# Four edits in three phases of one kernel: narrower products in attention, waits by chunk, a second buffer, loops written out

## The chip, the cores and the metric

The kernel runs on one core of a Trainium2 chip. The metric is the device time of one execution in microseconds (us): 3097.94 before, the median of three runs (3097.66 to 3098.14).

## The reference, cut to what matters

Input x is (32, 128, 512) fp32: 32 sequences of 128 tokens.

```python
x = x + attn(cond(x))          # cond: gates, four decaying traces, out = (soma*gate) @ Wout.T, layer norm
x = x + ffn(cond2(x))          # cond2: adapter per language and layer norm; ffn: 8 experts, top 2, capacity 512
# in attn, per batch and head (16 heads, 64 wide):
phi_q, phi_k = relu(q @ RF), relu(k @ RF)
kv    = einsum('bhnr,bhnd->bhrd', phi_k, v)
k_sum = phi_k.sum(axis=2)
out   = einsum('bhnr,bhrd->bhnd', phi_q, kv) / (einsum('bhnr,bhr->bhn', phi_q, k_sum)[..., None] + 1e-6)
# in cond: gate = sigmoid(temporal @ Wtemp.T + btemp)
```

## The kernel before

Each fp32 factor is split into a high and a low fp16 half, and a product is three fp16 passes (high x high, high x low, low x high; `PASSES`, `three_passes` L80). Three phases follow each other, each with its own buffers and semaphores. Every engine runs its own list of instructions in the order written; what holds them together are counters (`wait`, L64) that an instruction raises when it ends.

**Conditioning** (`cond_phase`) takes 8 trips of 4 sequences (512 tokens), written out. Near the end of trip i TensorE does four `y_transpose`, then the second gate, `gate2_chunk` L505: four output tiles e of 4 chunks x 3 passes, 12 products each. Its input ct_h is made chunk by chunk: VectorE adds (L795), ScalarE writes the high half (L659), VectorE the low half (L799, counter temp_lo). The first tile waits for all four chunks. Then comes `front` of trip i+2, absent in trips 6 and 7, and `out_block` L514, whose first block waits for all four chunks of the product (L810, prod_lo).

**Attention** (`attention_phase`) takes 32 slots, one per sequence b of trip g. In a slot TensorE does k and v for slot n (`k_or_v`, four groups), the kv products (L1317) and `attend` (L1334) for slot n-1, and the output and the adapter for slots n-1 and n-2, the routing for slot n-3. Heads go in pairs: one kv product is 128 x 128 with 130 moving columns (two heads and their sums of k), of which two of four blocks are wanted; six ScalarE copies (L1484) and six VectorE operations (L1557) bring those blocks, 64 partitions at a time, into a kv whose other blocks are zero. `attend` then multiplies 128 x 128 by 132 columns. 8 pairs x 3 passes are 24 products each. In the first slot of a trip the q of all four sequences is made (`q_block` L1305, 96 products), which needs a_ct of all four. SP loads, per slot: a_ct[b] (L1262) after v_mm of the trip before, then xr[b] (L1265) after xo_done of block b of the trip before; xo is made on POOL (L1715), two slots after its sequence. SP's list is in order, so the load of a_ct[3] stands behind the wait on xo_done of block 2. Trip 0 is written out, trips 1 to 7 are a hardware loop, the three tail slots written out.

**Experts** (`expert_phase`) take 16 passes p, two (k = 0, 1) for each of 8 experts, each of 8 pairs j of hidden chunks. A pair is seven half-size products of Strassen's kind (L1997, 42 matmuls of 256 columns), and the second layer of the pair before (L2041, 24 of 512 columns). VectorE makes the sums c11, c12 (L2159, L2162), c22 (L2170), which the fourth product waits for, and the halves of h (L2129, L2131); beside them, in the order of `vector_pass` L2144, the results of the last pass (`y_evacuate`, pairs 0 and 1), the weights of the next expert or the rest of this one (`pair_at` L1853 says which pair of weights is made in which pair), and the inputs of the next pass (pairs 5 to 7). In even passes (k = 0) weights are made in pairs 0 to 4, in odd ones in pairs 2 to 4; in pass 0 in pairs 0 to 6. Passes 1 to 14 are a loop of two passes (`run` L1843).

## Time and profile before

| | |
|---|---|
| median of three runs | 3097.94 us |
| the profiled execution: its own time | 3094.6 us |
| its span, first to last instruction | 3092.5 us |
| TensorE (PE) busy | 2907.5 us, 94% |
| VectorE (DVE), ScalarE (ACT), GpSimd (POOL) busy | 62%, 40%, 28% |
| conditioning, attention, experts, about | 0 to 775, 775 to 1745, 1745 to 3092 us |
| mean granted TensorE clock | 0.978 of 2.4 GHz |

A busy share says how full an engine is, not whether it holds the others up; for that the profile has waits (who waited for whom), a timeline and windows. PEld is the weight load of a product, which runs beside the products of others. Ends of TensorE's records are modelled.

### The profile page before, as it was taken

To read this page: it belongs to the slowest core of one execution; us is meant where nothing else is said; L and a number is where in the kernel's file an instruction comes from. 1 tells how busy PE (TensorE), PEld (TensorE's weight loads), DVE (VectorE), ACT (ScalarE), POOL (GpSimd) and SP (SyncE) were. 2 spreads that over 40 slices of the span, in tenths; PEclk is the share of its full clock that TensorE was granted. 3 is DMA by queue.
4 is the path that set the end of the run, shared out by engine and by line. 5 is a ranking of instruction groups with operands and counts; after the bars stand their busy time and mean duration, and the time that the engine had idled before them with its cause. 6 is when DMAs were issued, how large, how long until landed. Compare 5 with 4: busy or idle time off the path is not lost. (4 is left out here: it accounts for less than half of the span.)

```text
span 3092.5 us, 50880 instructions
## 1 busy us (share of the span) xinstructions
PE 2907.5 (94%) x18388; PEld 1729.8 (56%) x18388; DVE 1917.0 (62%) x4287; ACT 1228.2 (40%) x2451; POOL 854.8 (28%) x1028
## 2 busy tenths in 40 slices
PE   6999999986999999999999499999999999999998
PEld 3444544443555555555555266666666666666665
DVE  6555665554556557557557576767676767676763
ACT  5343334433433333333333254444454445444442
POOL 2444443332224334334334301111111111111100
PEclk9999999998999999999999699999999999999999
DMA  4000100000423223222222332323231323222311
GB/s 165 28 15 40 42 36 33 14 14 31 178 78 97 70 79 98 68 78 98 68 78 81 101 109 66 93 67 94 69 86 46 93 66 86 62 78 69 88 36 14
DMA packets 72406, 217.87 MB, mean 70 GB/s; under 512 B 14048, under 2 KB 14896, under 8 KB 67472
## 3 DMA queue, kind: packets, MB, share of 16 engines
q1 hardware_dynamic: 36240, 124.62, 11.3%
q0 software_dynamic: 26752, 73.83, 9.9%
q10 hardware_dynamic: 9216, 16.78, 1.4%
q8 instruction: 125, 2.05, 0.3%
q14 instruction: 73, 0.60, 0.1%
HBM read 175.30 MB, written 42.34 MB: 70 GB/s over the span
## 5 line engine op out<-in xcount | busy, mean ns | idle before, releaser
L2041 PE MATMUL e_bank<-e_w,e_hh 128*128 128x512 f16 x3072 | 725.7, 379 | 2.8 <-DVE e_ys L2141 2.4
L1997 PE MATMUL e_bank<-e_xs,e_w 128*128 128x256 f16 x5376 | 655.1, 274 | 25.6 <-DVE e_pre L2170 11.6
L1997 PEld LDWEIGHTS e_bank<-e_xs,e_w 128*128 128x128 f16 x5376 | 526.1, 98 | 162.9 <-issue 15.4
L2041 PEld LDWEIGHTS e_bank<-e_w,e_hh 128*128 128x128 f16 x3072 | 299.6, 98 | 286.3 <-issue 4.3
L881 POOL TENSOR_TENSOR c_acc<-c_acc,c_lagged 128x448 f32<-128x448 f32 (+6 forms) x224 | 171.3, 765 | 118.6 <-DVE c_lagged L777 103.4
L2129 DVE CAST e_hh<-e_hf 128x512 f16<-128x512 f32 x256 | 109.4, 427 | 148.7 <-ACT e_hf L2099 100.0
L86 PE MATMUL a_bank<-a_ct,a_wq 128*128 128x512 f16 x768 | 177.1, 395 | 11.4 <-DMA a_ct<-cond_t 10.9
L2131 DVE TENSOR_TENSOR e_hh<-e_hf,e_hh 128x512 f16<-128x512 f32 x256 | 177.3, 693 | 8.8
L2185 POOL TENSOR_TENSOR e_dummy<-e_dummy 128x1 f32<-128x1 f32 x84 | 49.1, 584 | 468.0 <-DVE e_ys L2141 466.6
L86 PE MATMUL a_bank<-a_wk,a_ct 128*128 128x512 f16 x768 | 176.1, 379 | 0.0
L86 PE MATMUL a_bank<-a_wv,a_ct 128*128 128x512 f16 x768 | 175.9, 379 | 0.0
L86 PE MATMUL a_bank<-a_wo,a_ot 128*128 128x512 f16 x768 | 171.0, 379 | 1.3 <-DVE a_ot L1628 1.3
L1921 DVE SCALAR_TENSOR_TENSOR e_w<-e_stage,e_w 128x512 f16<-128x512 f32 (+1 forms) x256 | 148.2, 620 | 11.9 <-ACT e_w L1911 11.9
L1723 POOL TENSOR_TENSOR a_rstd<-a_var_e,a_half_pow 128x1 f32<-128x1 f32 x32 | 28.9, 903 | 454.7 <-DVE a_var_e L1641 454.7
L2207 POOL DMA_INDIRECT out_dram<-e_ys,e_give x64 | 101.8, 1591 | 151.7 <-DVE e_ys L2141 135.4
L2089 ACT ACTIVATE e_p<-e_bank 128x256 f32<-128x256 f32 x128 | 49.0, 383 | 233.0 <-PE e_bank L1997 233.0
L2193 POOL COPY e_take<-e_slot_sb 128x4 int32 (+1 forms) x16 | 4.5, 279 | 482.8 <-PE e_bank L1989 479.4
L86 PEld LDWEIGHTS a_bank<-a_ct,a_wq 128*128 128x128 f16 x768 | 76.9, 101 | 108.8 <-issue 24.7
L86 PEld LDWEIGHTS a_bank<-a_wo,a_ot 128*128 128x128 f16 x768 | 75.0, 98 | 91.9 <-DVE a_ot L1628 1.4
L1619 DVE SCALAR_TENSOR_TENSOR a_phq<-a_bank,a_phq 128x512 f16<-128x512 f32 x64 | 44.2, 691 | 130.9 <-ACT a_phq L1501 130.9
L2112 ACT ACTIVATE e_hf<-e_pre 128x256 f32<-128x256 f32 x128 | 53.4, 417 | 178.4 <-DVE e_pre L2170 178.4
L86 PEld LDWEIGHTS a_bank<-a_wk,a_ct 128*128 128x128 f16 x768 | 75.0, 98 | 83.5
(280 smaller groups left out, 5125.8 us busy)
## 6 DMA issues: line engine op xcount, KB each, us to landing
e_stage<-in_experts_dram SPq DMA_DIRECT2D x128, 512.0 KB, 4.2
c_xt_in<-in_x_t_dram SPq DMA_DIRECT2D x8, 1024.0 KB, 7.6
c_x_in<-in_x_dram SPq DMA_DIRECT2D x8, 1024.0 KB, 5.1
cond_t<-c_prod_h SPq DMA_DIRECT2D x8, 1024.0 KB, 3.8
a_ct<-cond_t SPq DMA_DIRECT2D x32, 256.0 KB, 3.6
a_xr<-in_x_dram SPq DMA_DIRECT2D x32, 256.0 KB, 3.4
out_dram<-a_xo ACTq DMA_DIRECT2D x32, 256.0 KB, 2.0
tokens<-a_y ACTq DMA_DIRECT2D x32, 256.0 KB, 2.0
```

Of the source, the lines that this page charges most:

```text
L86: last = pe.matmul(out, lhs(a), rhs(b), start=(i == 0), stop=(i == n - 1))
L881: pool.tensor_tensor(late, late, blocks(lagged[:, LAG_AT[j]:LAG_AT[j] + LAG_SIZE[j]], L - j), ALU.add).then_inc(sum_done.sem, 1)
L1619: dve.scalar_tensor_tensor(phq[:, i, 1, :], bank[i % 2][:], 0.0, phq[:, i, 0, :], ALU.max, ALU.subtract).then_inc(q_lo.sem, 1)
L1921: return dve.scalar_tensor_tensor(dst_lo, src, WS, dst_hi, ALU.mult, ALU.subtract)
L1997: last = pe.matmul(out, w1[:, j, a, c, w, :], xs[:, k, b, c, x, :], start=(start and n == 0), stop=(n == 5), skip_group_check=not start)
L2041: last = pe.matmul(bank[4 + q][:], hh[:, f % 4, a, q * P:q * P + P], w2[:, f, w, :], start=(f == 0 and i == 0), stop=(f == FC - 1 and i == 2))
L2089: act.activation(p1[:], chain, ACT.Copy).then_inc(p1_copied.sem, 1)
L2112: act.activation(hf[:, 1, H:E], pre[:, 1, H:E], ACT.Gelu_apprx_tanh, scale=1.0 / WS).then_inc(gelu_22.sem, 1)
L2129: dve.tensor_copy(hh[:, f % 4, 0, :], hf[:, odd, :]).then_inc(h_hi.sem, 1)
L2131: dve.tensor_tensor(hh[:, f % 4, 1, :], hf[:, odd, :], hh[:, f % 4, 0, :], ALU.subtract).then_inc(h_lo.sem, 1)
L2185: pool.tensor_tensor(dummy[:, n:n + 1], dummy[:, 15:16], dummy[:, 15:16], ALU.add)
L2207: pool.indirect_dma_start(out=out, out_offset=bass.IndirectOffsetOnAxis(give[:, k, q:q + 1], 0), in_=ys[:, q, :], in_offset=None, bounds_c ...
```

## The change

In conditioning, `gate2_chunk` and `out_block` ask for their input chunk by chunk. In attention, a kv product is one head (64 weight columns, 65 moving columns), the even head of a pair into PSUM partitions 0 to 63, the odd into 64 to 127; the copies out are two of 260 columns on all partitions; `attend` has one head per product, 64 contraction rows, even heads on rows 0 to 63 into bank 2, odd ones on rows 64 to 127 into bank 3, head pair 7 into bank 4, shifted by one step so that the two never write the same bank at once (counter shared_mm). a_ct has two buffers, so its load waits for v_mm of two trips ago. kv needs no zeros any more; the weights staged in it get a buffer of their own. The loops over g, over the passes and over the experts are written out. `pair_at` makes, in even passes, the five weight pairs in pairs 0, 2, 3, 4, 5 instead of 0 to 4.

```diff
--- before.py
+++ after.py
@@ -505,25 +505,31 @@
         def gate2_chunk(pe, i, e):
...
-            if e == 0:
-                wait(pe, temp_lo, i, CH)
...
-            three_passes(pe, dense[e % 2][:], [(lambda h, c=c: wtemp[:, c, h, cols(e)], lambda h, c=c: ct_h[:, c, h, :])
-                                               for c in range(CH)]).then_inc(gate2_mm.sem, 1)
+            for c in range(CH):
+                if e == 0:
+                    wait(pe, temp_lo, i, c + 1)
+                for a, w in PASSES:
+                    last = pe.matmul(dense[e % 2][:], wtemp[:, c, a, cols(e)], ct_h[:, c, w, :],
+                                     start=(c == 0 and (a, w) == PASSES[0]), stop=(c == CH - 1 and (a, w) == PASSES[-1]))
+            last.then_inc(gate2_mm.sem, 1)
...
         def out_block(pe, i, b):
-            if b == 0:
-                wait(pe, prod_lo, i, CH)
-                if i == 0:
-                    pe.wait_ge(w_lo.sem, 6)
+            if b == 0 and i == 0:
+                pe.wait_ge(w_lo.sem, 6)
...
-            three_passes(pe, (dense + states)[b][:], [(lambda h, e=e: prod_h[:, e, h, cols(b)], lambda h, e=e: wout[:, e, h, :])
-                                                      for e in range(CH)]).then_inc(out_mm.sem, 1)
+            for e in range(CH):
+                if b == 0:
+                    wait(pe, prod_lo, i, e + 1)
+                for a, w in PASSES:
+                    last = pe.matmul((dense + states)[b][:], prod_h[:, e, a, cols(b)], wout[:, e, w, :],
+                                     start=(e == 0 and (a, w) == PASSES[0]), stop=(e == CH - 1 and (a, w) == PASSES[-1]))
+            last.then_inc(out_mm.sem, 1)
@@ -1031,11 +1037,12 @@
...
-        ct = sb("ct", [P, G, CH, 2, P], F16)
+        ct = sb("ct", [P, 2, G, CH, 2, P], F16)
...
-        kv = sb("kv", [P, 2, 2, 16, 66], F16)
+        kv = sb("kv", [P, 2, 2, HP, 66], F16)
+        v_stage = sb("v_stage", [P, 4 * E])
@@ -1083,11 +1090,10 @@
...
-        kv_flat = kv[:].bitcast(F32).rearrange("p a h n c -> p (a h n c)")
...
-                  (Wv, wv, 0, arow_flat), (WqT, wq, 4, ot_flat), (Wv, wv, 1, kv_flat),
+                  (Wv, wv, 0, arow_flat), (WqT, wq, 4, ot_flat), (Wv, wv, 1, v_stage[:]),
@@ -1187,8 +1193,6 @@
...
-            pool.wait_ge(fold_lo.sem, 24)
-            pool.memset(kv[:], 0.0).then_inc(z0.sem, 1)
@@ -1212,7 +1216,7 @@
         def all_set(eng):
...
-            eng.wait_ge(z0.sem, 11)
+            eng.wait_ge(z0.sem, 10)
@@ -1221,16 +1225,17 @@
...
-        ct_in, x_in = ([sem(f"{k}{i}", 1, 16) for i in range(G)] for k in ("ct_in", "x_in"))
+        x_in = [sem(f"x_in{i}", 1, 16) for i in range(G)]
+        ct_in = [[sem(f"ct_in{k}{i}", 1, 16) for i in range(G)] for k in range(2)]
...
-        kv_mm, o_mm, o_tr, att_mm = sem("kv_mm", G), sem("o_mm", G), sem("o_tr", G), sem("att_mm", G)
+        kv_mm, shared_mm, o_mm, o_tr, att_mm = sem("kv_mm", G), sem("shared_mm", G), sem("o_mm", G), sem("o_tr", G), sem("att_mm", G)
...
@@ -1249,19 +1254,23 @@
         def four(ap):
...
-        def pairs(q, width):
-            n = min(3, HP - 3 * q)
-            return n, bank[2 + q][:, 0:n * width]
+        def by_pair(ap):
+            return ap.rearrange("p (h a) -> p h a", a=2)
+        def attended(ab):
+            n, w = by_pair(nrm[:, ab, :]), o[:, ab, :].rearrange("p (h a c) -> p h a c", a=2, c=64)
+            return ((bank[2][:, 0:7 * 65], n[:, 0:7, 0], w[:, 0:7, 0, :]), (bank[3][:, 0:7 * 65], n[:, 0:7, 1], w[:, 0:7, 1, :]),
+                    (bank[4][:, 0:2 * 65], n[:, 7, :], w[:, 7, :, :]))
...
         def sync_slot(sp, g, b, heavy):
...
-                prev = earlier(g, b, G)
-                if prev:
-                    wait(sp, v_mm, prev[0], 2 * b + 2)
-                sp.dma_start(ct[:, b], cond_t[g][:, b]).then_inc(ct_in[b].sem, 16)
-                if prev:
-                    wait(sp, xo_done, prev[0], b + 1)
+                if g >= 2:
+                    wait(sp, v_mm, g - 2, 2 * b + 2)
+                sp.dma_start(ct[:, g % 2, b], cond_t[g][:, b]).then_inc(ct_in[g % 2][b].sem, 16)
+                if g >= 1:
+                    wait(sp, xo_done, g - 1, b + 1)
@@ -1286,7 +1295,7 @@
...
-                wait(pe, ct_in[b], g, 1)
+                wait(pe, ct_in[g % 2][b], g // 2, 1)
@@ -1299,19 +1308,19 @@
...
-            three_passes(pe, bank[i % 2][:], [(lambda h, c=c: ct[:, b, c, h, :], lambda h, c=c: w[:, c, h, half])
+            three_passes(pe, bank[i % 2][:], [(lambda h, c=c: ct[:, g % 2, b, c, h, :], lambda h, c=c: w[:, c, h, half])
...
         def q_block(pe, g, i):
...
-                wait(pe, ct_in[b], g, 1)
+                wait(pe, ct_in[g % 2][b], g // 2, 1)
...
-            three_passes(pe, bank[i % 2][:], [(lambda h, c=c: wq[:, c, h, i * P:i * P + P], lambda h, c=c: ct[:, :, c, h, :])
+            three_passes(pe, bank[i % 2][:], [(lambda h, c=c: wq[:, c, h, i * P:i * P + P], lambda h, c=c: ct[:, g % 2, :, c, h, :])
@@ -1325,21 +1334,29 @@
...
-                out = bank[2 + h // 3][:, (h % 3) * 130:(h % 3) * 130 + 130]
-                for i, (a, w) in enumerate(PASSES):
-                    last = pe.matmul(out, phk[:, b % 2, a, h * P:h * P + P], v_h[:, b % 2, w, 2 * h:2 * h + 2, :],
-                                     start=(i == 0), stop=(i == 2))
+                for i, (x, w) in enumerate(PASSES):
+                    for a in range(2):
+                        n = 2 * h + a
+                        last = pe.matmul(bank[2 + h // 4][64 * a:64 * a + 64, (h % 4) * 65:(h % 4) * 65 + 65],
+                                         phk[:, b % 2, x, 64 * n:64 * n + 64], v_h[:, b % 2, w, n, :],
+                                         start=(i == 0), stop=(i == 2))
...
         def attend(pe, t):
...
-            wait(pe, kv_lo, g, 6 * b + 6)
+            wait(pe, kv_lo, g, 2 * b + 2)
...
-            for h in range(HP):
-                out = bank[2 + h // 3][:, (h % 3) * 132:(h % 3) * 132 + 132]
-                for i, (a, w) in enumerate(PASSES):
-                    last = pe.matmul(out, phq[:, h, a, b * P:b * P + P], kv[:, b % 2, w, 2 * h:2 * h + 2, :],
-                                     start=(i == 0), stop=(i == 2))
+            for h0, h1 in zip((7, *range(7)), range(HP)):
+                if h1 == 7:
+                    wait(pe, shared_mm, g, b + 1)
+                for i, (x, w) in enumerate(PASSES):
+                    for a, h in ((0, h0), (1, h1)):
+                        out = bank[4][:, 65 * a:65 * a + 65] if h == 7 else bank[2 + a][:, 65 * h:65 * h + 65]
+                        rows = slice(64 * a, 64 * a + 64)
+                        last = pe.matmul(out, phq[rows, h, x, b * P:b * P + P], kv[rows, b % 2, w, h, 0:65],
+                                         start=(i == 0), stop=(i == 2))
+                        if (a, h, i) == (0, 7, 2):
+                            last.then_inc(shared_mm.sem, 1)
@@ -1476,13 +1493,9 @@
...
-                for q in range(3):
-                    n, src = pairs(q, 130)
-                    src = src.rearrange("p (n a c) -> p n a c", n=n, a=2)
-                    dst = kv[:, A[1] % 2, 0].rearrange("p (n a) c -> p n a c", a=2)[:, 3 * q:3 * q + n]
-                    for a in range(2):
-                        act.activation(dst[64 * a:64 * a + 64, :, a, 0:65], src[64 * a:64 * a + 64, :, a, :],
-                                       ACT.Copy, scale=1.0 / 16).then_inc(kv_hi.sem, 1)
+                for q in range(2):
+                    act.activation(kv[:, A[1] % 2, 0, 4 * q:4 * q + 4, 0:65], bank[2 + q][:, 0:260].rearrange("p (h c) -> p h c", c=65),
+                                   ACT.Copy, scale=1.0 / 16).then_inc(kv_hi.sem, 1)
@@ -1547,34 +1560,25 @@
...
-                for q in range(3):
-                    n, src = pairs(q, 130)
-                    src = src.rearrange("p (n a c) -> p n a c", n=n, a=2)
-                    halves = [kv[:, A[1] % 2, h].rearrange("p (n a) c -> p n a c", a=2)[:, 3 * q:3 * q + n] for h in range(2)]
-                    for a in range(2):
-                        rows = slice(64 * a, 64 * a + 64)
-                        wait(dve, kv_hi, A[0], 6 * A[1] + 2 * q + a + 1)
-                        dve.scalar_tensor_tensor(halves[1][rows, :, a, 0:65], src[rows, :, a, :], 1.0 / 16,
-                                                 halves[0][rows, :, a, 0:65], ALU.mult, ALU.subtract).then_inc(kv_lo.sem, 1)
+                for q in range(2):
+                    high, low = (kv[:, A[1] % 2, half, 4 * q:4 * q + 4, 0:65] for half in range(2))
+                    wait(dve, kv_hi, A[0], 2 * A[1] + q + 1)
+                    dve.scalar_tensor_tensor(low, bank[2 + q][:, 0:260].rearrange("p (h c) -> p h c", c=65), 1.0 / 16, high,
+                                             ALU.mult, ALU.subtract).then_inc(kv_lo.sem, 1)
...
-                for q in range(3):
-                    n, src = pairs(q, 132)
-                    last = dve.tensor_scalar(nrm[:, ab, 6 * q:6 * q + 2 * n], src.rearrange("p (h c) -> p h c", c=66)[:, :, 64],
-                                             16e-6, None, ALU.add)
+                for src, norm, _ in attended(ab):
+                    last = dve.tensor_scalar(norm, src.rearrange("p (h c) -> p h c", c=65)[:, :, 64], 16e-6, None, ALU.add)
...
-                for q in range(3):
-                    n, src = pairs(q, 132)
-                    last = dve.tensor_tensor(o[:, ab, 6 * q * 64:(6 * q + 2 * n) * 64].rearrange("p (h c) -> p h c", c=64),
-                                             src.rearrange("p (h c) -> p h c", c=66)[:, :, 0:64],
-                                             repeated(nrm[:, ab, 6 * q:6 * q + 2 * n], 2, 64), ALU.mult)
+                for src, norm, dst in attended(ab):
+                    last = dve.tensor_tensor(dst, src.rearrange("p (h c) -> p h c", c=65)[:, :, 0:64], repeated(norm, 2, 64), ALU.mult)
@@ -1739,7 +1743,7 @@
...
-            with eng.Fori(1, TRIPS) as g:
+            for g in range(1, TRIPS):
@@ -1841,11 +1845,8 @@
...
         def run(eng, one):
-            one(eng, 0, 0, 0)
-            with eng.Fori(1, EXPERTS) as t:
-                one(eng, 2 * t - 1, t - 1, 1)
-                one(eng, 2 * t, t, 0)
-            one(eng, PASSES_ALL - 1, EXPERTS - 1, 1)
+            for p in range(PASSES_ALL):
+                one(eng, p, p // 2, p % 2)
@@ -1857,7 +1858,8 @@
...
-            return (e, j + 3, (p - 1, 2 * j + 8)) if j < 5 else None
+            i = {0: 3, 2: 4, 3: 5, 4: 6, 5: 7}.get(j)
+            return (e, i, (p - 1, 2 * i + 2)) if i else None
@@ -2220,8 +2222,7 @@
...
             def _(sp):
...
-                load_expert(sp, 0)
-                with sp.Fori(1, EXPERTS) as e:
+                for e in range(EXPERTS):
```

## Rows read from the trace of the kernel before

**Rows 1.** Waits of TensorE: us in total, times, longest; whole run.

```profile
PE a_bank L1341 <- DVE a_kv L1557: 17.9, 31, 3.1
PE c_bank L86 <- DVE c_ct_h L799: 16.3, 7, 3.3
...
PE e_bank L1997 <- DVE e_pre L2170: 11.6, 10, 3.9
...
PE e_bank L1997 <- issue: 8.2, 6, 1.5
PE c_bank L86 <- DVE c_prod_h L810: 5.8, 2, 2.9
```

**Rows 2.** Timeline of TensorE (start, us, line, tiles, count, idle before): short and narrow products.

```profile
343.09 1.06 PE L483 MATMUL c_bank<-c_state_w,c_decay_out 128*32 128x512 f32 x8
344.09 1.47 PE L395 MATMUL c_bank<-c_x_h,c_wg 128*128 128x512 f16 x6
...
406.57 0.97 PE L374 MATMUL c_bank<-c_wn,c_h 128*128 128x32 f32 x8
407.38 10.52 PE L86 MATMUL c_bank<-c_wout,c_prod_h 128*128 128x512 f16 x48
...
884.22 0.17 PE L1409 MATMUL a_bank<-a_hit_h,a_before 128*128 128x16 f16 x1
884.25 0.17 PE L1410 MATMUL a_bank<-a_seen,a_ones 128*128 128x16 f16 x1
884.28 0.38 PE L86 MATMUL a_bank<-a_wv,a_ct 128*128 128x512 f16 x1
```

**Rows 3.** Timeline of all engines, conditioning, before the second gate of trip 4.

```profile
472.80 0.68 DVE L799 TENSOR_TENSOR c_ct_h<-c_acc,c_ct_h 128x512 f16<-128x512 f32 x1
...
473.29 0.60 PE L502 MATMUL c_bank<-c_cst,c_y_sb 128*128 128x128 f32 x4
...
474.54 1.47 DVE L799 TENSOR_TENSOR c_ct_h<-c_acc,c_ct_h 128x512 f16<-128x512 f32 x2
...
476.06 12.16 PE L86 MATMUL c_bank<-c_ct_h,c_wtemp 128*128 128x512 f16 x48 [2.17 <-DVE c_ct_h L799]
```

**Rows 4.** Windows around two second gates: busy us by engine, then the granted clock.

```profile
386.50:394.50 8.00, 5.83 (x30) 2.73 (x29) 3.88 (x5) 5.19 (x6) 4.07 (x1) 1.00 0.00 0
473.50:481.50 8.00, 5.83 (x22) 2.31 (x21) 2.28 (x4) 5.08 (x6) 4.07 (x1) 0.79 0.01 2
```

**Rows 5.** Timeline of one attention slot: kv products, copies, attend.

```profile
894.63 1.53 PE L1330 MATMUL a_bank<-a_v_h,a_phk 128*128 128x130 f16 x24
...
897.14 2.00 ACT L1484 ACTIVATE a_kv<-a_bank 64x195 f16<-64x195 f32 x6
...
897.89 2.17 DVE L1557 SCALAR_TENSOR_TENSOR a_kv<-a_bank,a_kv 64x195 f16<-64x195 f32 x6
...
900.12 1.56 PE L1341 MATMUL a_bank<-a_kv,a_phq 128*128 128x132 f16 x24 [0.48 <-DVE a_kv L1557]
```

**Rows 6.** The source line of attend: duration of one record, ns, min/median/max.

```profile
L1341 PE MATMUL a_bank<-a_kv,a_phq x768: 217/221/320, 834.5 to 1710.1; 128*128 128x132 f16 x192
```

**Rows 7.** Timelines of POOL, SP and TensorE before the q block of trip 1.

```profile
898.96 1.27 POOL L1715 TENSOR_TENSOR a_xo<-a_xr,a_bias_rows 128x512 f32<-128x512 f32 x1
...
900.97 0.33 SPq L1262 DMA_DIRECT2D a_ct<-cond_t  x1
...
904.77 22.58 PE L86 MATMUL a_bank<-a_ct,a_wq 128*128 128x512 f16 x96 [1.58 <-DMA a_ct<-cond_t]
```

**Rows 8.** TensorE in experts: pass 4 pair 1; pass 0 pair 5; jump before pass 5.

```profile
2112.65 2.76 PE L2041 MATMUL e_bank<-e_w,e_hh 128*128 128x512 f16 x12 [0.34 <-DVE e_ys L2141]
...
2118.22 0.83 PE L1997 MATMUL e_bank<-e_xs,e_w 128*128 128x256 f16 x6 [0.86 <-DVE e_pre L2170]
...
1833.03 0.83 PE L1997 MATMUL e_bank<-e_xs,e_w 128*128 128x256 f16 x6 [0.58 <-DVE e_pre L2170]
...
2182.23 3.45 PE L1997 MATMUL e_bank<-e_xs,e_w 128*128 128x256 f16 x30 [1.55 <-issue]
```

More of the change, by code:

```diff
@@ L1228, in attention_phase @@
         q_mm, k_mm, v_mm = sem("q_mm", HP), sem("k_mm", 2 * G), sem("v_mm", 2 * G)
-        kv_mm, o_mm, o_tr, att_mm = sem("kv_mm", G), sem("o_mm", G), sem("o_tr", G), sem("att_mm", G)
+        kv_mm, shared_mm, o_mm, o_tr, att_mm = sem("kv_mm", G), sem("shared_mm", G), sem("o_mm", G), sem("o_tr", G), sem("att_mm", G)
         x1_tr, h_mm, ad_mm, y_tr, route_mm, count_mm = (sem(k, G) for k in ("x1_tr", "h_mm", "ad_mm", "y_tr", "route_mm", "count_mm"))
-        q_hi, k_hi, v_hi, kv_hi, o_hi = sem("q_hi", HP), sem("k_hi", 2 * G), sem("v_hi", 2 * G), sem("kv_hi", 6 * G), sem("o_hi", 2 * G)
+        q_hi, k_hi, v_hi, kv_hi, o_hi = sem("q_hi", HP), sem("k_hi", 2 * G), sem("v_hi", 2 * G), sem("kv_hi", 2 * G), sem("o_hi", 2 * G)
         x1_hi, h_done, y_copied, exp_done, aw_hi = (sem(k, G) for k in ("x1_hi", "h_done", "y_copied", "exp_done", "aw_hi"))
-        q_lo, k_lo, v_lo, kv_lo, o_lo = sem("q_lo", HP), sem("k_lo", 2 * G), sem("v_lo", 2 * G), sem("kv_lo", 6 * G), sem("o_lo", 2 * G)
+        q_lo, k_lo, v_lo, kv_lo, o_lo = sem("q_lo", HP), sem("k_lo", 2 * G), sem("v_lo", 2 * G), sem("kv_lo", 2 * G), sem("o_lo", 2 * G)
         nrm_add, nrm_inv, o_done, x1_done, x1_lo, h_hi, h_lo = (sem(k, G) for k in ("nrm_add", "nrm_inv", "o_done", "x1_done", "x1_lo", "h_hi", "h_lo"))
```

## Prediction

> **What bounds the kernel now.** I read the waits by engine first, then the timeline of the stretches they name. TensorE is busy nearly all of the span in all three phases, so a saving is worth what it takes off TensorE's own line, and an idle of another engine is worth nothing. The waits of TensorE [rows 1] name the places that the diff touches: 16.3 us for the low halves of the temporal result before the second gate (seven trips; the eighth has one like it), 5.8 us for the low halves of the product before the output (the last two trips), 17.9 us for a_kv before `attend` (31 slots), and in the experts 11.6 us for e_pre and 8.2 us of "issue" at six jumps back of the loop. The a_ct load before the q block comes to it in seven trips. One reading rule holds for all: a 512-column product is drawn 0.38 us long, but the next one starts 0.216 us after it (884.28 and 407.38 in [rows 2]: 48 in 10.52 us, (10.52 - 0.38)/47); so an idle of x behind such products costs x + 0.16 us.
>
> **Conditioning, waits by chunk.** Now the twelve products of the first gate tile wait for the fourth chunk. In [rows 3] the last four transposes end at 473.89 as drawn, some 0.16 earlier on TensorE's own line (473.73); the first chunk is long ready, the second at 473.48 (472.80 + 0.68), the third and fourth about 475.3 and at 476.01 (L799 x2), and TensorE starts at 476.06. After the change the nine products of chunks 0 to 2 lie before 476.06: the third may start at about 475.3, the fourth starts when the block starts today. Worth 9 x 0.216 = 1.94 us. I take it for eight trips; the last is like it. The output block has the same shape in the last two trips only (in the others the front of trip i+2 covers the wait), 1.94 us each. Ten times 1.94 is 19.4 us. What is late next is the sigmoid of gate tile 0, which stands behind ScalarE's x copy and table load and which tile 2 needs 24 products, 5.2 us, after the start; I count nothing for it, a bound is a few tenths per trip.
>
> The clock comes with it. Over the 8 us around the start of this block the granted clock is 1.00 in one trip and 0.79 in the other [rows 4], between its levels 2.4 and 1.2 GHz; 0.79 is what seven of the eight gate blocks show, and the last output block too, each time just after the idle. The price is read from 48 products at either level: 12.16 [rows 3] against 10.52 us [rows 2], 1.64 us. With 2.2 us of idle cut to about 0.3, I count six of the dips as gone (trips 0, 1, 2, 4, 5, 6; the last trip keeps idle places of its own): 9.8 us. Bounds: 0 and 8 x 1.64 = 13.1. Conditioning: 29.2 us.
>
> **Attention, per slot.** The 24 kv products start 0.057 us apart ((1.53 - 0.22)/23, [rows 5, 6]), 1.37 us; the 24 of `attend` 0.058 apart, 1.40 us. Three parts.
>
> The a_kv wait: six ScalarE copies take 2.00 us, six VectorE operations follow to 900.06, and TensorE idles 0.48 [rows 5]. One of 195 columns takes some 0.33 to 0.36 (2.00/6, 2.17/6), so one of 260 somewhat over 0.4; with two of each the chain ends near 897.14 + 0.85 + 0.5 = 898.5, and TensorE's line gets there only at 900.12 - 0.64 = 899.48. The wait goes: 0.48 + 0.16 = 0.64 us. Next in line is nothing before `attend`: phi q is long done.
>
> `attend` in row halves: 48 products of 64 rows and 65 columns, alternating between two halves of the array. No row shows row halves. Nearest is L483 [rows 2]: four column quarters, two records of 512 fp32 columns each, and the next full product starts 1.00 us after the first of the eight. In turn, even at the 0.216 of an fp16 product, they would be 1.73: the quarters ran together. So 24 rounds. One round is the stream, half of 0.058, 0.029, or the start-to-start floor seen for 16 columns, 0.03 (884.22 to 884.25, [rows 2]); 0.031 taken, 0.74 us. A change of tiling costs between 0 and 0.28 us ((1.00 - 2 x 0.216)/2, all of it charged to the two changes around L483); I take 0.1, low, since fp32 columns will be slower than fp16 ones, and two changes per group: 0.94 us, a gain of 0.46. Bounds: 0.74 (gain 0.66) and everything in turn, 48 x (0.030 + 0.031) + 0.2 = 3.13 (loss 1.73).
>
> kv in column halves: 48 products, 64 weight columns each. The stream would again be 0.031, but the weight loads may be longer. Eight fp32 products of only 32 columns [rows 2] start 0.101 apart ((407.38 - 406.57)/8): that is the load of 128 columns, so 64 columns are 0.051. The full-width fp16 load of 884.22 fits into 0.03. A half-width load is neither; I take 0.051, since it is not the kind that the 0.03 row shows: 24 x 0.051 + 0.2 = 1.42, a loss of 0.05. Bounds: 0.74 (gain 0.63) and 48 x (0.051 + 0.031) + 0.2 = 4.14 (loss 2.77).
>
> The Trainium skill (TensorEngine Tiling (Array Packing), Key Properties and Restrictions) speaks against this part twice: a change of tiling mode drains the engine, and column tiling switches fast weight load off. By it the kv products would gain nothing and the two entries and exits per slot would cost; the trace leaves at most 0.28 us per change at L483, and no row shows an fp16 load of a half.
>
> A slot gains 0.64 + 0.46 - 0.05 = 1.05 us. That holds for 24 slots (three of the first trip, three of each of seven): 25.2 us. The first slot of the tail, where the whole kv chain is exposed, gains about 1.2 of the chain and 0.4 of the products, 1.6 us. The added `shared_mm` wait stands before the last head: it asks for a product issued some 37 records earlier, 37 x 0.031/2 = 0.6 us, and only TensorE's later work is queued behind it: 0. The 66th column, the memset of kv and its wait lie in the setup, beside TensorE's folds: 0.
>
> **The second ct buffer: nothing.** The q block waits for block 3 of ct. In SP's queue that load stands behind the wait on xo_done of block 2 of the trip before, for the xr load. In [rows 7] POOL ends L1715 at 900.22, SP issues xr and then ct at 900.97, and TensorE starts at 904.77, 3.8 later. The v_mm wait that goes asked for a product of the slot before, older than the xo_done that SP had just waited for. So the load stays where it is, hung on POOL's chain, which is hung on the slot before; whatever a q slot's kv and `attend` save is waited away again, and its idle grows from 1.58 to some 2.3. I give 0.3 us of 0 to 1.05 to each of the seven for one POOL operation (L1686) and register steps on SP that the written-out loop lacks: 2.1 us. Its clock dips stay. Attention: 28.9 us.
>
> **Experts.** In even passes VectorE has two evacuations and a weight pair both in pair 0 and in pair 1; pair 1 then idles TensorE by 0.34 and 0.86 us [rows 8], 1.20 + 2 x 0.16 = 1.52. Without weights in pair 1 four sums and five low halves leave VectorE there, far more than the lateness. Seven passes: 10.6 us. But pair 7 of the weights now meets x_first_sums in pair 5. Pass 0 does just that today: 0.58 us idle before the fourth product [rows 8], 0.74 us. Seven times: -5.2 us. (Its weights are needed two pairs later, so the wait for e_w behind it doesn't come.) Bounds: nothing, and twice that.
>
> Loops written out: six jumps back cost 8.2 us of "issue" (one of them, 1.55, stands in the timeline, [rows 1, 8]) + 6 x 0.16 = 9.2 us, all gone. In attention TensorE has no "issue" wait at the jumps, so nothing there. POOL's dummies are off the path. Experts: 14.6 us.
>
> **Sum.** 29.2 + 28.9 + 14.6 = 72.7 us. The profiled run took 3094.6 us, so 3021.9 in its terms; the median of the three runs is 3.3 us above it, so 3025.2, and I forecast 3025.
>
> **Rivals.**
> - *Half-width loads are as cheap as the full ones* (for it: the 0.03 row): kv 0.94 instead of 1.42, 25 slots, -12 us: 3013. 0.17.
> - *The two halves load one after the other*, the multiplication still hidden: kv 48 x 0.051 + 0.2 = 2.65, `attend` 1.64, 1.93 us per slot worse than forecast, 25 slots, +48: 3073. Against it: L483's quarters. 0.10.
> - *Slower: nothing overlaps in the halves.* Place: kv and `attend`, each product behind its own load: 4.14 + 3.13 against 1.37 + 1.40 now, +4.5, less 0.64, 3.9 us per slot; 25 slots 96 us, and 2.0 in the seven q slots beyond their slack, 14. Against 29.2 + 14.6 + 2 of gains: +65, 3163. It decides from about 4.9 us for the two groups together. 0.04.
> - *The clock dips stay* in conditioning though the idle is gone: +9.8, 3035. 0.09.
> - *The ct wait does go*: 7 x (1.58 + 0.16 + 0.75 + 1.64) = 29: 2996. Against: the order in SP's queue. 0.04.
> - *Written-out code stalls the sequencers now and then*: one 1.7 us stall in each of 21 written-out trips and pass pairs, +36: 3061. Against: conditioning is written out and shows none. 0.06.
>
> The forecast has 0.50. The range, 2998 to 3062, holds all but the halves in turn, the slower case and the vanished ct wait. Faster by over 0.2% (about 6 us, what a measurement tells from no change): 0.95; slower 0.04; same 0.01.
>
> **What would show it.** The second gate starts some 2 us earlier relative to the last transposes, with the clock at 1.00; a slot is some 1.05 us shorter; `attend` has no a_kv wait; the kv group lasts about 1.4 and `attend` about 0.95; the q block still waits for a_ct, longer than now; even passes have no idle before the fourth product of pair 1 and some 0.6 us of it in pair 5; no 1.5 us gap between pass pairs. A slot that is less than 0.4 us shorter, or a kv group above 2 us, would make the forecast wrong.

## The result, and the profile after

The changed kernel takes 3020.6 us (median of four runs), the kernel before 3097.8 in the same session: ratio 0.975, 95% interval 0.973 to 0.977. The profiled execution took 3020.3 us, 74.3 less than the one of before; the prediction's sum was 72.7, the forecast 3025. The parts of that sum did not all come out: in attention two errors of 9.3 and 11.8 us had opposite signs, and that the total is so close is luck.

Starts of the same products in the two traces divide the gain by phase. The first kv group of attention starts at 798.70 instead of 830.28 us, the last `attend` at 1649.62 instead of 1707.88, pass 0 of the experts at 1708.0 instead of 1768.1, the span ends at 3018.5 instead of 3092.5. So conditioning gave 31.6 us, attention 26.7, the passage to the experts 1.9 and the experts 13.9. The passage holds the last `attend` group, to the next product 0.84 instead of 2.38 us, but a short dip of the clock lay in it before, and the usual 1.40 us make it 0.6. The rest can't be credited to the change: from the last `attend` to pass 0 the thirteen traces of this document take 58.1 to 63.2 us, though no edit but that of `attend` touches this stretch.

The waits of TensorE (us in total, times, longest), to be held against [rows 1]. One more row of before belongs to them:

```profile
PE a_bank L86 <- DMA a_ct<-cond_t: 10.9, 7, 1.7
```

After:

```profile
PE a_bank L86 <- DMA a_ct<-cond_t: 21.9, 7, 4.0
...
PE e_bank L1999 <- DVE e_pre L2172: 9.7, 10, 3.9
...
PE a_bank L1356 <- DVE a_kv L1566: 1.6, 1, 1.6
PE c_bank L530 <- DVE c_prod_h L816: 1.6, 2, 0.8
PE e_bank L2043 <- DVE e_ys L2143: 1.3, 7, 0.2
...
PE c_bank L513 <- DVE c_ct_h L805: 0.8, 3, 0.4
```

Of the five waits of [rows 1] "issue" is gone, a_kv is left once instead of 31 times, c_ct_h went from 16.3 to 0.8 us and c_prod_h from 5.8 to 1.6; e_pre lost little (11.6 to 9.7), since most of it only moved to another pair. The a_ct wait doubled, in the same seven trips.

**Conditioning.** The timeline before the second gate of trip 4 (start, us, engine, line, idle before), to be held against [rows 3]:

```profile
458.13 0.60 PE L502 MATMUL c_bank<-c_cst,c_y_sb 128*128 128x128 f32 x4
...
459.86 0.60 PE L502 MATMUL c_bank<-c_cst,c_y_sb 128*128 128x128 f32 x4
...
460.30 1.94 PE L513 MATMUL c_bank<-c_ct_h,c_wtemp 128*128 128x512 f16 x7
460.50 0.69 DVE L801 TENSOR_TENSOR c_acc<-c_bank,c_acc 128x512 f32<-128x512 f32 x1 [0.44 <-PE c_bank L502]
461.11 1.47 DVE L805 TENSOR_TENSOR c_ct_h<-c_acc,c_ct_h 128x512 f16<-128x512 f32 x2
```

The products start right behind the last transposes, while VectorE still works on the last two chunks. From the record before it to its first product a gate block had 2.45 us, now 0.11; inside, its 48 products spread over 10.55 us from first to last, where 10.15 is the pace without idle. So 2.34 - 0.40 = 1.94 us per block. The last gate block and the two output blocks that waited before come to the same 1.94 us, the clock aside, by 3.06 to 3.10 us of idle gone and products spread wider by 1.11 to 1.16. Windows around the gates of trips 3 and 4, busy us by engine, then the granted clock, to be held against [rows 4]:

```profile
371.00:379.00 8.00, 7.91 (x41) 3.81 (x40) 4.36 (x7) 5.16 (x7) 0.21 (x1) 1.00 0.00 0
456.00:464.00 8.00, 7.91 (x41) 3.84 (x40) 4.30 (x7) 5.22 (x7) 0.27 (x1) 1.00 0.01 2
```

TensorE is busy 7.91 of 8 us in both (5.83 before) and the clock is 1.00 in both.

**Attention slot**, to be held against [rows 5]; the last row is the source line of kv, duration of one record in ns, min/median/max:

```profile
858.71 0.95 PE L1340 MATMUL a_bank<-a_v_h,a_phk 128*64 128x65 f16 x48
...
860.78 0.67 ACT L1497 ACTIVATE a_kv<-a_bank 128x260 f16<-128x260 f32 x2
...
861.52 0.76 DVE L1566 SCALAR_TENSOR_TENSOR a_kv<-a_bank,a_kv 128x260 f16<-128x260 f32 x2
...
863.21 0.91 PE L1356 MATMUL a_bank<-a_kv,a_phq 64*128 64x65 f16 x48
```

```profile
L1340 PE MATMUL a_bank<-a_v_h,a_phk x1536: 191/195/218, 798.7 to 1646.8; 128*64 128x65 f16 x192
```

A row's length is not its cost: one record is drawn 195 ns long, but 48 of them, drawn 0.95 us together, follow each other at (0.95 - 0.195)/47 = 0.016 us. The a_kv chain is ready at 862.28, 0.93 us before `attend`. A slot that has no q block takes 21.50 us from kv to kv instead of 22.93.

**The q block of trip 1**, in the rows of POOL, SP and TensorE, to be held against [rows 7], with the clock of its window:

```profile
862.79 1.27 POOL L1719 TENSOR_TENSOR a_xo<-a_xr,a_bias_rows 128x512 f32<-128x512 f32 x1
...
864.09 0.33 SPq L1274 DMA_DIRECT2D a_xr<-in_x_dram  x1
...
864.47 0.85 SPq L1271 DMA_DIRECT2D a_ct<-cond_t  x1
...
869.09 23.62 PE L86 MATMUL a_bank<-a_ct,a_wq 128*128 128x512 f16 x96 [3.34 <-DMA a_ct<-cond_t]
```

```profile
869.00:875.00 6.00, 5.91 (x15) 2.14 (x16) 0.00 (x0) 0.60 (x1) 0.00 (x0) 0.53 0.00 0
875.00:892.00 17.00, 17.00 (x81) 7.74 (x79) 4.84 (x7) 3.58 (x6) 0.00 (x0) 1.00 0.00 1
```

POOL, SP's xr, SP's ct and the q block stand in the same order as before, only the idle is twice as long, and over the first 6 us of the block the mean clock is 0.53, almost all of it at the lower level (0.50). A slot with the q block takes 48.2 us in the mean instead of 46.8.

**Experts.** TensorE in pass 2, around pairs 1 and 5, to be held against [rows 8]:

```profile
1884.76 3.33 PE L1999 MATMUL e_bank<-e_xs,e_w 128*128 128x256 f16 x29
1888.28 2.76 PE L2043 MATMUL e_bank<-e_w,e_hh 128*128 128x512 f16 x12 [0.19 <-DVE e_ys L2143]
1890.88 0.82 PE L1999 MATMUL e_bank<-e_xs,e_w 128*128 128x256 f16 x6
...
1932.34 1.46 PE L2043 MATMUL e_bank<-e_w,e_hh 128*128 128x512 f16 x6
1934.39 0.83 PE L1999 MATMUL e_bank<-e_xs,e_w 128*128 128x256 f16 x6 [0.59 <-DVE e_pre L2172]
```

Of pair 1's two idle places the e_pre one is gone, the e_ys one is 0.19 instead of 0.34, and pair 5 has a new one, 0.59. In the table of experiment 5, pairs are timed from the first L1999 product of one to that of the next.

### The profile page after: what moved, and what is told of

Read it like the earlier page. It is cut to its first block and busy times, and to the rows that moved or that the text cites. A ratio compares the mean times of both kernels' runs of the same rounds, so it can differ in the third digit from the quotient of the medians.

```text
span 3018.5 us, 50557 instructions
## 1 busy us (share of the span) xinstructions
PE 2872.6 (95%) x19924; PEld 1690.2 (56%) x19924; DVE 1881.7 (62%) x4159; ACT 1189.4 (39%) x2323; POOL 811.6 (27%) x887
## 3 DMA queue, kind: packets, MB, share of 16 engines
q1 hardware_dynamic: 36240, 124.62, 11.7%
## 5 line engine op out<-in xcount | busy, mean ns | idle before, releaser
L1999 PE MATMUL e_bank<-e_xs,e_w 128*128 128x256 f16 x5376 | 653.8, 274 | 15.1 <-DVE e_pre L2172 9.7
L1999 PEld LDWEIGHTS e_bank<-e_xs,e_w 128*128 128x128 f16 x5376 | 526.7, 98 | 149.7 <-DVE e_pre L2172 10.2
L86 PE MATMUL a_bank<-a_ct,a_wq 128*128 128x512 f16 x768 | 185.9, 408 | 22.4 <-DMA a_ct<-cond_t 21.9
L1482 ACT ACTIVATE a_phk<-a_bank 128x512 f16<-128x512 f32 x64 | 38.2, 597 | 228.5 <-PE a_bank L86 228.5
L1542 DVE SCALAR_TENSOR_TENSOR a_phk<-a_bank,a_phk 128x512 f16<-128x512 f32 x64 | 44.2, 691 | 127.2 <-ACT a_phk L1482 127.2
```

Source lines behind the costliest of these rows:

```text
L86: last = pe.matmul(out, lhs(a), rhs(b), start=(i == 0), stop=(i == n - 1))
L1542: dve.scalar_tensor_tensor(phk[:, b % 2, 1, part], bank[i][:], 0.0, phk[:, b % 2, 0, part], ALU.max, ALU.subtract).then_inc(k_lo.sem, 1)
L1999: last = pe.matmul(out, w1[:, j, a, c, w, :], xs[:, k, b, c, x, :], start=(start and n == 0), stop=(n == 5), skip_group_check=not start)
```

## Experiments

Times are medians beside the kernel before on the same chip; "changed" is the changed kernel, 3020.6 us.

| kernel | us | against before |
|---|---|---|
| ct loads ahead of xr | 2980.9 | 0.963 [0.962, 0.965] |
| one ct buffer | 3020.6 | 0.977 [0.975, 0.978] |
| conditioning part alone | 3061.4 | 0.990 [0.988, 0.991] |
| halves in turn, 24 and 24 | 3049.8 | 0.986 [0.984, 0.987] |
| halves alternating every 3 | 3022.7 | 0.976 [0.975, 0.978] |
| halves every 6 (kv), 12 (attend) | 3034.7, one run | |
| x sums later in pair 5 | 3018.6, one run | |
| evacuations earlier | 3019.7, one run | |
| weight pairs as before | 3023.0 | 0.977 [0.975, 0.979] |
| loops in registers, one ct buffer | 3032.8 | 0.980 [0.979, 0.982] |
| three of the moves together | 2974.5 | 0.961 [0.960, 0.962] |

**1. The conditioning part alone.** The kernel before with `gate2_chunk` and `out_block` of the diff, nothing else:

```diff
-            if e == 0:
-                wait(pe, temp_lo, i, CH)
+            for c in range(CH):
+                if e == 0:
+                    wait(pe, temp_lo, i, c + 1)
...
-            if b == 0:
-                wait(pe, prod_lo, i, CH)
+            for e in range(CH):
+                if b == 0:
+                    wait(pe, prod_lo, i, e + 1)
```

> The kernel before with the waits by chunk in conditioning alone (second gate and output block). Theory (idle goes and the clock dips with it): ten blocks gain 1.94 us each, 19.4, and seven of the eight short clock dips of the phase go at 1.65 us, 11.6: 31 us, 3064 us, the first kv group at 799 instead of 830 us. Rival 1 (the clock has a share of its own that the attention edits changed): 19.4 us only, 3075. Rival 2 (part of the 31.6 us seen came through the other edits): less than 25 us gained.

32.9 us by the medians (3094.4 to 3061.4); in its trace the first kv group starts at 799.94 us, 30.3 earlier than before, and c_ct_h and c_prod_h wait 0.8 and 1.6 us as in the changed kernel; the a_kv, e_pre and "issue" waits stay as they were before (18.0, 11.7, 8.1 us). Its trace has one short dip of the clock more in this phase than that of the changed kernel, two of the eight instead of one. The theory holds: the phase's gain belongs to this part, with the clock.

**2. ct loads ahead of the xr loads.** The dependency is untouched; SP's queue is in another order.

```diff
-                if g >= 2:
-                    wait(sp, v_mm, g - 2, 2 * b + 2)
-                sp.dma_start(ct[:, g % 2, b], cond_t[g][:, b])...
+                for n in (b,) if g == 0 else range(G) if b == 0 else ():
+                    if g >= 2:
+                        wait(sp, v_mm, g - 2, 2 * n + 2)
+                    sp.dma_start(ct[:, g % 2, n], cond_t[g][:, n])...
                 if g >= 1:
                     wait(sp, xo_done, g - 1, b + 1)
```

> The changed kernel, but SP issues the four ct loads of a trip together, ahead of the trip's first xr load, so they no longer stand behind the waits on xo_done (the second ct buffer allows it). Theory (SP's order is what makes the q block wait, and the idle is what lowers the clock): the wait for a_ct, 21.9 us in seven trips, goes; the q block starts about 0.2 us instead of 3.4 us after the record before it, and its 96 products take 20.7 us at clock 1.00 instead of 23.4, so 5.9 us per trip, 41 us in all, 2979 us. Rival 1 (the clock falls there by itself): only the 22 us of waiting go and 7 dips of 1.65 us or more stay, 2990 to 2998. Rival 2 (something else is ready just as late, POOL's chain or the phi k low half): at most a few us gained, 3015 to 3020.

2980.9, 40 us under the changed kernel. SP now issues the four loads of trip 1 together, from 767.25 us, where the xr loads begin at 821.05. The q block stands right behind the fp32 products of L1418, with no idle, and the window over it is at clock 1.00:

```profile
767.25 2.59 SPq L1272 DMA_DIRECT2D a_ct<-cond_t  x4
...
865.13 0.84 PE L86 MATMUL a_bank<-a_x1t,a_aw 128*128 128x128 f16 x12
865.81 1.01 PE L1418 MATMUL a_bank<-a_wr,a_yt 128*128 128x8 f32 x8
866.67 0.59 PE L86 MATMUL a_bank<-a_ct,a_wq 128*128 128x512 f16 x2
```

```profile
866.00:890.00 24.00, 24.00 (x117) 11.28 (x117) 8.97 (x28) 5.50 (x11) 0.37 (x1) 1.00 0.05 16
```

The seven q blocks now start 0.11 us after the record before them (3.4 in the mean in the changed kernel) and last 20.72 us (23.4). A trip takes 106.72 instead of 112.6 us. Both rivals fall: the order in SP's queue caused the wait, and the clock went with the idle.

**3. One ct buffer.**

```diff
-                if g >= 2:
-                    wait(sp, v_mm, g - 2, 2 * b + 2)
-                sp.dma_start(ct[:, g % 2, b], cond_t[g][:, b])...
+                if g >= 1:
+                    wait(sp, v_mm, g - 1, 2 * b + 2)
+                sp.dma_start(ct[:, 0, b], cond_t[g][:, b])...
```

> The changed kernel with one ct buffer instead of two, each load waiting for the last v product of its block one trip earlier. Theory (the load hangs on xo_done in SP's queue, and the v product is older than that): same time as the changed kernel, 3020 us, the same 22 us of a_ct wait in seven trips. Rival (the second buffer does shorten the load's way): the wait before the q block grows by more than 1 us per trip, 3027 us or more.

3020.6, a_ct waits 20.7 us in seven trips (21.9). The second buffer alone is worth nothing. Whether experiment 2 needs it is not shown: no run puts the loads ahead with one buffer. Each load would then wait for the last v product of its sequence, and the last of these starts 15.0 us before the q block in experiment 2's trace, while a ct load lands 4.2 us (median, changed kernel) after it is issued. An estimate from these two numbers is that one buffer would do too, as long as the xr loads behind it still come in time.

**4. The halves of the array, in turn and alternating.** The same 48 products per group, in another order; here for kv, likewise in `attend`.

```diff
-            for h in range(HP):
-                for i, (x, w) in enumerate(PASSES):
-                    for a in range(2):
+            for a in range(2):
+                for h in range(HP):
+                    for i, (x, w) in enumerate(PASSES):
```

> The changed kernel, but the 48 products of the kv group and of attend go one half of the array after the other (24 records on the first half, then 24 on the second) instead of alternating. Theory A (two halves run side by side, each no faster than a full product of that length, 0.030 us for 64 or 65 columns): without alternation 48 x 0.030 = 1.45 us in place of 0.76 and 0.72, so 1.4 us more per slot for both groups, 24 slots, 34 us: 3054. Theory B (a half product costs 0.016 us by itself, load and stream alike): no difference, 3020. Between the two if only the weight loads of one kind of half overlap; the two groups are read apart in the trace.

```profile
863.27 1.61 PE L1340 MATMUL a_bank<-a_v_h,a_phk 128*64 128x65 f16 x48
...
868.43 1.54 PE L1356 MATMUL a_bank<-a_kv,a_phq 64*128 64x65 f16 x48
```

From first to last start 1.42 us (kv) and 1.35 (attend), 47 times 0.030 and 0.029, where alternating gives 0.76 and 0.72. Slots are 22.79 us, 1.29 longer, and the kernel 3049.8. Theory A holds: on one half a product of 65 columns costs 0.029 to 0.030 us, about half of the 0.057 that a full one of 130 columns took; the gain is that two run at once. The forecast of the time, 3054, was 4 us too high; the q blocks' idle gave part of it back, their slots taking 47.1 us in the mean instead of 48.2. Nor do column halves pay for their weights: 0.030 us per record with the load in it, against 0.029 for the row halves.

The next kernel changes half after each head's three products:

```diff
-                for i, (x, w) in enumerate(PASSES):
-                    for a in range(2):
+                for a in range(2):
+                    for i, (x, w) in enumerate(PASSES):
```

> The changed kernel, but in the kv group and in attend the halves alternate after every three records (one head's three products on one half, then three on the other) instead of after every record. Theory A (a record overlaps only with the one issued next to it, when that is on the other half): of six records two steps are short (0.016) or nothing and four are full (0.030), 8 x (4 x 0.030 + 2 x 0.016) = 1.2 us per group in place of 0.76, 0.9 us more per slot, 24 slots, 21 us less what the q block's wait gives back: 3039 us. Theory B (the engine looks further ahead in its queue and keeps both halves busy): 0.76 us as when alternating, 3020 us. Theory C (no overlap left): 1.42 us as with whole halves in turn, 3050 us.

```profile
860.58 0.96 PE L1340 MATMUL a_bank<-a_v_h,a_phk 128*64 128x65 f16 x48
...
865.09 0.92 PE L1356 MATMUL a_bank<-a_kv,a_phq 64*128 64x65 f16 x48
```

Theory A fell here: 0.765 and 0.728 us from first to last start, 3022.7, as good as strict alternation. So work for the idle half is taken from behind work for the busy one. How far, the next run asked; for kv its edit is

```diff
-            for h in range(HP):
+            for a, h in [(a, h) for pair in range(0, HP, 2) for a in range(2) for h in (pair, pair + 1)]:
```

and `attend` likewise with four heads at a time.

> The changed kernel, but the halves alternate after every six records in the kv group and after every twelve in attend. It asks how far TensorE takes work for the idle half from behind work for the busy one. Measured so far: 0.76 and 0.72 us from first to last record with alternation after one record, 0.77 and 0.73 after three, 1.42 and 1.35 after 24. Theory A (a few records, about three, are looked past): six and twelve give values between, about 1.1 us for kv and 1.25 for attend. Theory B (as many as wanted, and only the last block of 24 had nothing on the other half left beside it): both stay at 0.77 and 0.73. Time 3020 to 3040 us.

```profile
860.87 1.04 PE L1340 MATMUL a_bank<-a_v_h,a_phk 128*64 128x65 f16 x48
...
865.46 1.33 PE L1356 MATMUL a_bank<-a_kv,a_phq 64*128 64x65 f16 x48
```

kv in sixes 0.85 us, `attend` in twelves 1.14. Blocks of six have seven changes of half and blocks of 24 one, so a change is worth (1.42 - 0.85)/6 = 0.09 us; for twelves (1.35 - 1.14)/2 = 0.10. That is about three records of 0.030. Theory A of this run holds, with sizes (1.1 and 1.25) guessed too high. The single records say the same more directly. The first record of each half in a group is drawn longer than all others (218 ns in kv, where the rest have 192 to 198), so it can be told apart: in the kernel with 24 and 24 the second half's first record is the 22nd to start in the kv groups and in the `attend` groups, in sixes the 4th, in twelves the 10th, each time three places ahead of its turn.

**5. The experts, piece by piece.** The first kernel of this group makes the weights of the even passes in pairs 0 to 4 again, with the loops still written out:

```diff
-            i = {0: 3, 2: 4, 3: 5, 4: 6, 5: 7}.get(j)
-            return (e, i, (p - 1, 2 * i + 2)) if i else None
+            return (e, j + 3, (p - 1, 2 * j + 8)) if j < 5 else None
```

> The changed kernel with the weight pairs of the even passes in pairs 0 to 4 again (as before the change), the loops still written out. Theory (moving the pairs is worth little, the jumps more): pair 1 of seven even passes goes from 10.57 back to 11.76 us, pair 5 from 10.53 back to 9.77, so 8.3 us lost and 5.4 won, 3 us slower, 3023 us; no 1.5 us gap between pass pairs. Rival (the jump's gap was partly the late work of pair 1 seen from the other side): pair 1 differs from 11.76, or pair 7 from 9.76, by more than 0.3 us.

The second kernel of this group puts the register loops back (and has one ct buffer, which a loop in registers needs here):

```diff
-            for p in range(PASSES_ALL):
-                one(eng, p, p // 2, p % 2)
+            one(eng, 0, 0, 0)
+            with eng.Fori(1, EXPERTS) as t:
+                one(eng, 2 * t - 1, t - 1, 1)
+                one(eng, 2 * t, t, 0)
+            one(eng, PASSES_ALL - 1, EXPERTS - 1, 1)
```

> The changed kernel with one ct buffer and with the loops of attention and experts in registers again. Theory (the jump back costs TensorE about 1.7 us in the experts, where it waits for nothing else, and nothing in attention, where the q block waits for ct anyway): against the kernel with one ct buffer and written-out loops (3020 us) the experts take 9 to 10 us more, pair 7 of six even passes 11.1 to 11.5 us instead of 9.76, and attention within 2 us: 3030 us. Rival 1 (register steps cost every slot): slots above 21.50 us. Rival 2 (the jump costs attention too): trips of attention 1 us longer or more, 3037.

| even passes | pair 1 | pair 5 | pair 7, at a jump |
|---|---|---|---|
| before | 11.76 | 9.77 | 11.0 to 11.5 |
| weight pairs as before, loops written out | 11.61 to 11.65 | 9.76 | 9.76 |
| changed, but loops in registers | 10.72 | 10.6 | 10.9 to 11.5 |
| changed | 10.57 | 10.53 | 9.76 |

The times are as expected, with one thing that was not: pair 1 with the old weight pairs takes 0.11 to 0.15 us less than before, and pairs 1 and 5 with the loops in registers 0.15 and 0.1 more than without. So the register loop also costs inside the pass; that it is the register steps of the loop is argued, not shown. Moving the weight pair alone is worth 7 x (1.06 - 0.77) = 2.0 us, at the edge of what the medians tell (3023.0 against 3020.6). The row of a jump in the looped kernel:

```profile
1959.87 3.45 PE L2003 MATMUL e_bank<-e_xs,e_w 128*128 128x256 f16 x30 [1.60 <-issue]
```

In attention that kernel waits longer for a_ct, 26.0 us in seven trips against 20.7 with one buffer and written-out loops, 0.76 per trip. Yet its trips take the same time, 111.9 to 113.0 us against 112.1 to 112.8 (trip 0 left out), since four of its seven q blocks met the shorter stretch of low clock (3.4 instead of 6.8 us; one of seven with written-out loops). That a jump costs attention nothing is therefore not shown. Of the 11.5 us between the two spans 10.5 lie behind the last `attend`.

**6. What VectorE does last.** Two moves inside a pass, each alone.

```diff
-                if more and j == 5:
-                    x_first_sums(dve, p + 1)
                 wait(dve, m7, p, j + 1)
...
+                if more and j == 5:
+                    x_first_sums(dve, p + 1)
```

> The changed kernel, but in pair 5 of a pass VectorE makes the first two sums of the next pass's x after the second e_pre of the pair instead of ahead of it. Theory (the two sums of 512 columns, together with the low halves of the moved weight pair 7, make e_pre late, and that is all of the excess): pair 5 of the seven even passes after pass 0 takes 9.76 us instead of 10.53, 5.4 us in all, and pass 0's pair 5 gains some of its 1.1 too; 3014 to 3015 us. Rival (VectorE's work in pair 5 is too much in any order, and e_hh is late next): pair 5 stays above 10.1 or pair 6 grows by what pair 5 loses.

Pair 5 of the seven even passes takes 9.76 us, as expected, and no pair after it grows, but in pass 0 pairs 5 and 6 together take 23.7 instead of 22.4 us: that part of the forecast was wrong in sign.

```diff
-                if j == 1 and not is_first(p):
-                    wait(dve, y_mm, p - 1, FC)
-                    y_evacuate(dve, p - 1, 1 - k, range(2, Q))
...
+                if j == 0 and not is_first(p):
+                    wait(dve, y_mm, p - 1, FC)
+                    y_evacuate(dve, p - 1, 1 - k, range(2, Q))
                 h_halves(dve, p, j, 1)
```

> The changed kernel, but the two evacuations of the pass before that stand at the head of pair 1 on VectorE come ahead of the second halves of pair 0's hidden chunk. Theory (the second layer's first product of the new pass waits for the last evacuation, e_ys, 0.2 us idle and 0.16 more per even pass): pair 1 of the seven even passes takes 10.20 us instead of 10.57, 2.6 us in all, 3018 us. Rival (the late thing is VectorE's e_pre of pair 1, behind the same work in either order): pair 1 stays at 10.5 or above.

Pair 1 takes 10.20 us in all seven, 2.6 us in all. The single times of these two runs say nothing at this size; the pairs do.

**7. Together.**

The edits of experiments 2 and 6, with the x sums kept in their old place in pass 0:

```diff
+                if more and j == 5 and is_first(p):
+                    x_first_sums(dve, p + 1)
                 wait(dve, m7, p, j + 1)
...
+                if more and j == 5 and not is_first(p):
+                    x_first_sums(dve, p + 1)
```

> The changed kernel with three moves that each took away one wait it left: the four ct loads of a trip ahead of its xr loads, the first two sums of x after the second e_pre of pair 5 (not in pass 0, where that cost 1.3 us over pairs 5 and 6), and the evacuations ahead of the hidden halves. Theory (three independent places): 41 us for the ct loads, as measured alone (2981 against 3021), 7 x 0.77 = 5.4 and 7 x 0.37 = 2.6 in the experts: 2973 us. Rival (the two moves in the experts push each other's work later): pairs 1 or 5 above 10.25 and 9.8 us, 2976 to 2981.

2974.5 us, ratio to the kernel before 0.961, and about 1.5% under the changed kernel. Pairs 1 and 5 are at 10.20 and 9.77 us, q slots at 42.22: the moves do not disturb each other.

## Why the prediction was right, and which terms were wrong

**Conditioning, forecast 29.2, measured 31.6.** The wait term was exact: 1.94 us for each of the ten blocks, 19.4. Of the eight short dips of the clock in the phase, seven are gone, not six, by the changes of clock level in the trace; at the 1.64 us of [rows 2, 3] that is 11.5 instead of 9.8. Start-up differed by 0.6 us, which has no term.

**Attention, forecast 28.9, measured 26.7.** Here two errors nearly cancelled, by luck.
- The a_kv wait: 0.64 us, as forecast.
- `attend`: forecast a gain of 0.46. Its 48 records and what follows to the next product last 0.84 us, with 0.10 for the entry 0.94: as forecast, down to the 0.1 us for a change of tiling.
- kv: forecast a loss of 0.05, measured a gain of 0.35. The 0.35 includes 0.05 us by which the transposes behind the kv group came to last longer. The step that failed is "A half-width load is neither; I take 0.051": that took the price from fp32 loads of the full width. The record costs 0.030 on one half (experiment 4), load and stream together. This was the first rival (0.17); its 12 us were nearly right, 25 times 0.40 is 10.
- So a slot gained 1.43 us and not 1.05; the 24 slots gave 34.5 instead of 25.2. The first slot of the tail, forecast 1.6, gave 1.9 up to the start of `attend` and, the clock aside, 0.6 in it.
- The q slots: forecast a gain of 2.1 us over seven, measured a loss of 9.7. The place was right, "whatever a q slot's kv and `attend` save is waited away again": the gap before the block (start to start) went from 1.81 to 3.38 us in the mean, 1.57 more, where 0.7 was written: all of the 1.43 that a slot saves, and 0.14 on top. The 0.3 us given to each for what the written-out loop lacks was too little by itself (0.76 less wait in experiment 5's pair of kernels) and is not to be seen in the sum. The step that failed is "Its clock dips stay". They doubled: in this execution each of the seven is 6.8 us long, where six of seven had 3.4. The block took 23.41 us instead of 22.15 in the mean, 7 x 1.26 = 8.8 us that stood in no term. With the 0.14 that makes 9.8.
- The second ct buffer: nothing, as forecast (experiment 3).

**Experts, forecast 14.6, measured 13.9.** The six jumps: pair 7 lost 9.2 us in all, the number of the forecast. Pair 5: 7 x 0.76 = 5.3, forecast 5.2. Pair 1: forecast 10.6, measured 7 x 1.19 = 8.3. The step charged both idle places to the weights; the first is the evacuation's own, and 0.19 + 0.16 us of it stayed (experiment 6 removes it by order alone). Pass 0 started 1.5 us better in pairs 0 and 1, but pair 0 of pass 0 takes 11.7 to 12.8 us in the thirteen traces, none of whose edits touches it, so this can't be called a gain of the change.

**The rivals.** Written-out code stalls nowhere: slots without a q block are 21.50 us and steady pairs 9.76 and 10.20 to the hundredth. "The ct wait goes" (0.04) was rightly small for this change, since the order in SP's queue held it; it undervalued the prize. It put 29 us on it; experiment 2 gave 40, because the waits and dips had meanwhile grown (7 x (3.27 + 2.69) = 41.7 from the traces: gap and block of each trip). On the halves, the Trainium skill (TensorEngine Tiling (Array Packing), Restrictions) says that column tiling switches fast weight load off. The trace has no flag for that, but nothing was lost by it here: 0.030 us per record on a column half, its load in it, against 0.029 on a row half and 0.057 for the full product of twice the columns. The Trainium skill (TensorEngine Tiling (Array Packing), Key Properties) also says that a change of tiling mode drains the engine. The trace agrees that a change costs time: the first narrow product comes 0.09 and 0.10 us later than a full one would at the two entries of a slot, and the first full product starts 0.13 and 0.12 us after the last narrow one at the two exits.

## What to carry to other kernels

A second buffer is worth only what the queue in front of it lets through: read which wait the issuing engine stands at when the transfer should start, reorder that queue first, and then ask whether the buffer is still needed. When work behind a late transfer is made faster, the saving turns into idle, and the longer idle can bring a longer stretch of low clock behind it (here 1.25 us per trip), so that the place ends up slower than it was; look at the block behind each remaining wait before counting the gain. Small products that use half the array should be ordered so that the halves change every one to three records, and their price should be taken from start-to-start distances of the same type, not of fp32.

## What the runs showed of the hardware

- *Halves of the array.* Alternating, two fp16 products of 64 or 65 columns start every 0.032 us; on one half they start every 0.030. TensorE looks past about three records of a busy half (changes of half every 3, 6, 12, 24 records: 0.765, 0.85, 1.14, 1.35 to 1.42 us for 48). In the group with 24 and 24 the second half begins at place 22 instead of 25. Were starts strictly in order, 16 blocks of three would need at least 47 x 0.030 - 15 x 0.030 = 0.96 us, and 0.765 was measured. The Trainium skill (TensorE: Matmul & The Clock Gate, Part 3: Packing small matmuls) says that matmuls start and end strictly in order; these runs speak against that, as to the starts, for products on different halves. Ends are modelled, so the traces say nothing of them.
- *Clock.* All thirteen traces, 91 q blocks. A start-to-start gap of 0.11 us before the block (experiments 2 and 7) brought no dip in 14 of 14 cases; gaps of 1.45 to 2.79 us brought 3.4 us at the level of 1.2 GHz in 22 of 26 cases, none in three and 6.8 us in one; gaps of 2.82 to 4.61 us brought 6.8 us in 44 of 51 cases and 3.4 in seven. So a longer idle brings the longer dip, but not every time, and what a dip costs the block differs at the same idle: after 1.83 and 1.84 us in one trace the block lasted 20.73 and 22.41 us. Of a long dip, more can fall into the idle itself when that is longer: with 6.8 us the blocks lasted 23.3 to 23.7 us after gaps of 2.8 to 3.0, and 22.8 to 22.9 in the three cases after 4.6.
- *Jumps.* A jump back of the register loop costs TensorE 1.2 to 1.8 us where it waits for nothing else; in attention, where it waits for a_ct anyway, the loop lengthened that wait by 0.76 us per trip; the trips came out no longer, with shorter dips of the clock in that execution.
